# Token tables by one-hot products, adding scatters, and a refilled second expert stage

**Profile.** One profiled execution on the slowest core, in us unless ns is written; L12 is line 12 of the kernel. 1 busy time (PEld: TensorE's weight loads), 2 busy tenths in 40 slices (PEclk: granted clock), 3 DMA queues, 4 the chain that ended last, 5 costly groups with the idle time before them and its releaser, 6 DMA issues. The chain is left out here.

```text
span 1863.1 us, 35948 instructions
## 1 busy us (share of the span) xinstructions
PE 1671.5 (90%) x12171; PEld 991.8 (53%) x12171; DVE 1131.6 (61%) x1989; ACT 860.8 (46%) x1767; POOL 185.4 (10%) x279
## 2 busy tenths in 40 slices
PE   7999969999999989868958999369999999989697
PEld 3444425445444546436837888224444454456686
DVE  5677758888888847256530000368888888746211
ACT  2222217777777757313411111027777777746222
POOL 1312210000000010001030000310000000000000
PEclk9999979999999999988977999769999999999699
DMA  5577776434443320000097999443444344130242
GB/s 186 180 219 199 191 160 122 70 57 62 68 64 55 52 102 1 1 0 1 1 265 217 311 307 336 134 68 61 61 68 63 55 68 68 18 92 1 68 138 77
DMA packets 146011, 198.71 MB, mean 107 GB/s; under 512 B 26104, under 2 KB 119136, under 8 KB 139548
## 3 DMA queue, kind: packets, MB, share of 16 engines
q1 hardware_dynamic: 142324, 193.54, 43.6%
q0 software_dynamic: 1536, 2.17, 0.4%
q10 hardware_dynamic: 2064, 1.87, 0.3%
HBM read 159.08 MB, written 43.11 MB: 109 GB/s over the span
## 5 line engine op out<-in xcount | busy, mean ns | idle before, releaser
L1196 DVE TENSOR_REDUCE top<-ps 128x1 f32<-128x1024 f32 x512 | 603.4, 1219 | 82.8 <-PE ps L1086 69.7
L1184 ACT ACTIVATE probs<-ps 128x512 f32<-128x512 f32 x1024 | 558.4, 599 | 203.4 <-PE ps L1107 191.0
L1107 PE MATMUL ps<-qst,kst 105*128 105x256 bf16 x2048 | 353.5, 275 | 7.8 <-DVE qst L1208 2.8
L1086 PE MATMUL ps<-kst,qst 105*128 105x512 bf16 x1024 | 316.6, 393 | 34.8 <-POOL qst L1040 28.5
L1107 PEld LDWEIGHTS ps<-qst,kst 105*128 105x128 bf16 x2048 | 169.7, 99 | 228.1 <-ACT probs L1184 86.4
L1121 PE MATMUL ps_o<-probs,vst 128*32 128x256 f32 x4096 | 274.1, 385 | 2.3 <-ACT probs L1184 2.3
L1121 PEld LDWEIGHTS ps_o<-probs,vst 128*32 128x32 f32 x4096 | 106.8, 109 | 113.2 <-issue 51.3
L1086 PEld LDWEIGHTS ps<-kst,qst 105*128 105x128 bf16 x1024 | 90.0, 99 | 102.2 <-issue 59.8
L2037 PE MATMUL ps_h<-xe,wgu 128*128 128x80 f32 x1024 | 126.6, 285 | 3.2 <-DMA wgu<-in_L_ffn_wu_dram 1.5
L2037 PEld LDWEIGHTS ps_h<-xe,wgu 128*128 128x128 f32 x1024 | 123.4, 201 | 4.8 <-DMA wgu<-in_L_ffn_wu_dram 2.2
L486 PE MATMUL ps_k<-ctxT,wk 128*128 128x512 f32 x256 | 121.6, 597 | 1.3 <-DVE square_weights L651 1.3
(11 more groups left out here) (352 smaller groups left out, 1801.6 us busy)
## 6 DMA issues: line engine op xcount, KB each, us to landing
kst<-kd SPq DMA_DIRECT2D x384, 128.0 KB
kd<-kp SPq DMA_DIRECT2D x64, 384.0 KB, 2.9
wgu<-in_L_ffn_wg_dram SPq DMA_DIRECT2D x32, 512.0 KB, 4.8
wgu<-in_L_ffn_wu_dram SPq DMA_DIRECT2D x32, 512.0 KB, 6.5
wd<-in_L_ffn_wd_dram SPq DMA_DIRECT2D x32, 512.0 KB, 6.7
w<-in_L_ffn_w_dram SPq DMA_DIRECT2D x16, 1024.0 KB, 5.5
ctx_sb<-in_ctx_dram SPq DMA_DIRECT2D x16, 512.0 KB, 6.0
vd<-square_weights SPq DMA_DIRECT2D x16, 512.0 KB, 4.1
```

The lines of the kernel that those rows point to most:

```text
L1086: mm = pe.matmul(ps1[:, slot1(m, u), x * 512:(x + 1) * 512], qst[:, m, qt * P:(qt + 1) * P], kst[:, m, c * W1 + x * 512:c * W1 + (x + 1) * ...
L1107: mm = pe.matmul(ps2[:, SCORES2[u], x, :], kst[:, m, kt * P:(kt + 1) * P], qst[:, m, :], start=True, stop=True)
L1184: nc.scalar.activation(probs[:, u % SLOTS, :, :], ps2[:, SCORES2[u], :, :], ACT.Exp).then_inc(probs_ready, 1)
L1196: v.tensor_reduce(top[:, b, u // NC1, u % NC1:u % NC1 + 1], ps1[:, slot1(m, u), :], AX, ALU.max).then_inc(mx, 1)
```

**Starting point.**

| what | before |
|---|---|
| median of 3 runs | 1872.88 us |
| profiled execution, time / span | 1864.94 us / 1863.1 us |
| TensorE busy | 1671.5 us, 90% |
| VectorE busy | 1131.6 us, 61% |
| ScalarE busy | 860.8 us, 46% |
| GpSimd busy | 185.4 us, 10% |
| first expert stage, start / first expert product / end of the last sum | 931.7 / 985.2 / 1199.1 us |
| DMA in the span's slices from 978 to 1164 us | 217 to 336 GB/s, engines 70 to 90% busy or more |

**Task.**

```python
# layer 0: 32 experts in 8 groups, 4 per token, capacity 80, plus a shared expert
shared = silu(xf @ sg) * (xf @ su) @ sd
group_scores = l2norm(xf) @ l2norm(group_centroids).T          # 4 best of 8 groups
expert_scores = l2norm(xf) @ l2norm(expert_centroids).T + bias # 4 best in those groups
gates = softmax(top_scores)
pos = cumsum(onehot)[...] - 1; keep = pos < capacity           # place in the expert's buffer
buf[e, pos] = xf[token]
out_e = (silu(buf @ wg) * (buf @ wu)) @ wd
routed = zeros.at[token].add(out_e[e, pos] * gate * keep)
x = x + shared + routed
# layer 1: 8 experts, each chooses its 65 best tokens of every batch row
h = gelu(tokens @ w1 + b1); y = h @ w2 + b2
x = x.at[sel_idx].add(y * gate_vals)
```

**Change tried.** In the first stage, each expert's list of tokens and gates is now made by products of a one-hot matrix (token by slot) with a table of token number and gate (the gate in three bf16 parts), four experts at a time. GpSimd gathers the 80 rows of an expert by that list from a plain copy of the tokens in DRAM, four experts ahead, and scatters the weighed result with an addition into a DRAM copy of residual plus shared expert; each scatter waits for the one before. At the end the sum is read back. The router's weights, gate and up weights of the shared expert are loaded during the stage before, the shared expert's products stand between those of the routing, the expert loop is unrolled, and fewer loads of the next stage's values stand ahead of the loop, more inside it. That stage waits for the values of one batch row at a time. The zeroing of the old buffer at the kernel's start is gone. In the second stage the gather, turning and combination stand between the products up, the products down wait for each hidden block, and the mask is made earlier.

```diff
+                sp.dma_start(xrows.rearrange("(t p) d -> p t d", p=P), xn[:, :, :]).then_inc(rows_out, 16)
+                sp.dma_start(shd[:, :, :], inp["L0_ffn_sd"].rearrange("(c p) f -> p c f", p=P)).then_inc(shd_in, 16)
...
-                sp.wait_ge(scattered, 16 * NT * TOPK)
-                for e in range(XB):
-                    load_x(e)
+                sp.wait_ge(base_ready, 1)
+                sp.dma_start(yrows.rearrange("(t p) d -> p t d", p=P), dst[:, :, :]).then_inc(base_out, 16)
...
+                    if e % GE == GE - 1 and VSOON + e // GE < VLATE:
+                        next_cross.load_v(sp, VSOON + e // GE)
+                sp.wait_ge(y_added, 16 * E0)
+                sp.dma_start(dst[:, :, :], yrows.rearrange("(t p) d -> p t d", p=P)).then_inc(y_back, 16)
                 for part in range(VLATE, VPARTS):
                     next_cross.load_v(sp, part)
+                sp.wait_ge(y_back, 16)
...
+                def fetch(e):
+                    nc.gpsimd.indirect_dma_start(
+                        xr[:, e % XB, :], None, xrows, bass.IndirectOffsetOnAxis(token[:, e:e + 1], 0),
+                        bounds_check=N - 1, oob_is_err=False).then_inc(x_in[e % XB], 16)
...
+                for e in range(E0):
+                    if e + XB < E0:
+                        if (e + XB) % GE == 0:
+                            pool.wait_ge(slots_ready, (e + XB) // GE + 1)
+                        pool.wait_ge(x_turned, e + 1)
+                        fetch(e + XB)
+                    pool.wait_ge(y_copied, e + 1)
+                    if e:
+                        pool.wait_ge(y_added, 16 * e)
+                    nc.gpsimd.indirect_dma_start(
+                        yrows, bass.IndirectOffsetOnAxis(token[:, e:e + 1], 0), ye[:, e % 2, :], None,
+                        bounds_check=N - 1, oob_is_err=False, compute_op=ALU.add).then_inc(y_added, 16)
...
+                def table(j):
+                    pe.wait_ge(onehot_ready, j + 1)
...
+                    for i in range(GE):
+                        for t in range(NT):
+                            mm = pe.matmul(tab[:, i, :], onehot[:, j % 2, i, t, :], vals[:, t, GE * j + i, :],
+                                           start=(t == 0), stop=(t == NT - 1))
+                    mm.then_inc(tab_made, 1)
...
+                for e in range(E0):
+                    if e + 2 < E0:
+                        turn(e + 2)
+                    if e % GE == 1 and e // GE + 2 < NGROUP:
+                        table(e // GE + 2)
+                    if e + 1 < E0:
+                        up(e + 1)
+                    down(e)
...
+                    if e >= 2:
+                        act.wait_ge(y_added, 16 * (e - 1))
+                    nc.scalar.activation(ye[:, e % 2, :], ps_y[0:CAP0, e % 2, :], ACT.Copy,
+                                         scale=share[:, e:e + 1]).then_inc(y_copied, 1)
...
+                def one_hot(j):
+                    if j >= 2:
+                        dve.wait_ge(tab_made, j - 1)
+                    slots = bc(bc(pr.cf("iota")[:, 1:CAP0 + 1], 1, NT), 1, GE)
+                    here = bc(place[:, :, GE * j:GE * (j + 1)].rearrange("p t e -> p e t"), 3, CAP0)
+                    v.tensor_tensor(onehot[:, j % 2, :, :, :], slots, here, ALU.is_equal).then_inc(onehot_ready, 1)
+
+                def slots_of(j):
+                    dve.wait_ge(tab_made, j + 1)
+                    link(v.tensor_reduce(which[:, :], tab[:, :, 0:2], AX, ALU.add))
+                    link(v.tensor_scalar(token[:, GE * j:GE * (j + 1)], which[:, :], FAR, None, ALU.add))
+                    v.tensor_reduce(share[:, GE * j:GE * (j + 1)], tab[:, :, 2:NV], AX, ALU.add).then_inc(slots_ready, 1)
...
+                def between(e, b, place, f):
+
+                    before, after = place != "first", place != "last"
+                    if f == 1 and before:
+                        turn_y(e - 1, 1 - b)
+                    if f in (2, 3) and after:
+                        gather(e + 1, 1 - b, f - 2)
+                    if f in (4, 5) and before:
+                        combine(e - 1, 1 - b, f - 4)
+                    if f == 6 and after:
+                        turn_comb(e + 1, 1 - b)
...
                         mm.then_inc(h_made, 1)
-                    if place != "first":
-                        turn_y(e - 1, 1 - b)
-                    if place != "last":
-                        gather(e + 1, 1 - b)
-                    if place != "first":
-                        combine(e - 1, 1 - b)
-                    pe.wait_ge(h_done, FT1 * e + FT1)
+                        between(e, b, place, f)
...
                     if place == "first":
                         dispatch(1, 1, "second")
+                    if not (isinstance(e, int) and e >= E1 - 2):
+                        dispatch(e + 2, b, "")
                     dve.wait_ge(y_made, e + 1)
```

More of the change, by code:

```diff
@@ L318, in __init__ @@
         self.q_in = [pr.sem(st, f"q_stacks_in{c}") for c in range(C)]
-        self.aux_in, self.v_in = pr.sem(st, "q_aux_in"), pr.sem(st, "v_in")
+        self.aux_in = pr.sem(st, "q_aux_in")
+        self.v_in = [pr.sem(st, f"v_in{b}") for b in range(B)]
         self.n_aux = 16 * (3 if L == 0 else 1)
-        self.n_v = 16 * VPARTS
+        self.n_v = 16 * VPARTS // B
     def open_queries(self, st):
@@ L1842, in top_mask, with __init__, begin, experts0 @@
     link(v.tensor_tensor(sel, gt, eq, ALU.add))
-def experts0(pr, xn, xT, residual, dst, next_cross, ahead):
+class Experts0Start:
+    def __init__(self, pr, st):
+        self.pr = pr
+        self.cen = pr.sb(st, "cen", [G0 + E0, D])
+        self.bias = pr.sb(st, "ebias", [P, E0])
+        self.r_in, self.sh_in = pr.sem(st, "r_in"), pr.sem(st, "sh_in")
+    def begin(self, sp, gate_rows, up_rows):
+        inp = self.pr.inp
+        self.shg = [rows.rearrange("p (c f) -> p c f", c=C) for rows in (gate_rows, up_rows)]
+        sp.dma_start(self.cen[0:G0, :], inp["L0_ffn_group_centroids"]).then_inc(self.r_in, 16)
+        sp.dma_start(self.cen[G0:G0 + E0, :], inp["L0_ffn_expert_centroids"]).then_inc(self.r_in, 16)
+        sp.dma_start(self.bias[:, :], inp["L0_ffn_bias"].partition_broadcast(P)).then_inc(self.r_in, 16)
+        for i, name in enumerate(("L0_ffn_sg", "L0_ffn_su")):
+            sp.dma_start(self.shg[i], inp[name].rearrange("(c p) f -> p c f", p=P)).then_inc(self.sh_in, 16)
+def experts0(pr, start, xn, xT, residual, dst, next_cross, ahead):
     nc, inp = pr.nc, pr.inp
     R = G0 + E0
[L1850 to L1855, removed]
+    XB = 4
+    GE = 4
+    NGROUP = E0 // GE
+    NV = 5
+    FAR = 1024.0
+    VSOON, VLATE = 2, 9
+    cen, bias, shg = start.cen, start.bias, start.shg
+    xrows = nc.dram_tensor("expert_rows_in", [N, D], F32, kind="Internal").ap()
+    yrows = nc.dram_tensor("expert_rows_out", [N, D], F32, kind="Internal").ap()
     with ExitStack() as st:
@@ L1870, in experts0 @@
         a, b, count = sb("a", [P, NT, E0]), sb("b", [P, NT, E0]), sb("count", [P, NT, E0])
[L1871 to L1874, removed]
+        gate, rest, place = sb("gate", [P, NT, E0]), sb("rest", [P, NT, E0]), sb("place", [P, NT, E0])
+        vals = sb("vals", [P, NT, E0, NV], BF16)
+        onehot = sb("onehot", [P, 2, GE, NT, CAP0], BF16)
+        token = sb("token", [CAP0, E0], mybir.dt.uint32)
+        share, which = sb("share", [CAP0, E0]), sb("which", [CAP0, GE])
         xr = sb("xr", [CAP0, XB, D])
@@ L1895, in experts0 @@
-        sh_made, sh_silu, sh_h, sh_added, row_ready, scattered = (pr.sem(st, n) for n in (
-            "sh_made", "sh_silu", "sh_h", "sh_added", "row_ready", "rows_scattered"))
-        base_ready = pr.sem(st, "base_ready")
+        squares, roots, steps, cen_ready, cturned, scored, ex, sel_ready, placed = (pr.sem(st, n) for n in (
+            "squares", "roots", "steps", "cen_ready", "cturned", "scored", "expd", "sel_ready", "placed"))
+        shd_in, sh_made, sh_silu, sh_h, sh_added, base_ready = (pr.sem(st, n) for n in (
+            "shd_in", "sh_made", "sh_silu", "sh_h", "sh_added", "base_ready"))
@@ L1898, in experts0 @@
+        ids_ready, onehot_ready, tab_made, slots_ready, xr_cleared = (pr.sem(st, n) for n in (
+            "ids_ready", "onehot_ready", "table_made", "slots_ready", "xr_cleared"))
         x_turned, x_copied, h_made, silu_done, h_done, y_made, y_copied = (pr.sem(st, n) for n in (
             "x_turned", "x_copied", "h_made", "silu_done", "h_done", "y_made", "y_copied"))
-        gu_in, d_in, y_out = ([pr.sem(st, f"{n}{i}") for i in range(2)] for n in ("gu_in", "d_in", "y_out"))
+        rows_out, base_out, y_added = (pr.sem(st, n) for n in ("rows_out", "base_out", "y_added"))
@@ L1901, in experts0 @@
+        gu_in, d_in = ([pr.sem(st, f"{n}{i}") for i in range(2)] for n in ("gu_in", "d_in"))
         x_in = [pr.sem(st, f"x_in{i}") for i in range(XB)]
-        came_back = [pr.sem(st, f"came_back{t}") for t in range(NT)]
-        def experts(eng, body):
```

(220 more changed lines are left out.)

108 lines of the change are left out of this document (40 added, 68 removed).

**Effect.** Run time went down by 1.5%.

The change takes the median from 1874.78 to 1846.16 us (four runs each; 1840.93 to 1849.44 after): ratio 0.985, 95% interval 0.981 to 0.988, so 22 to 35 us less. The profiled execution of after took 1849.44 us.

| stretch (us) | before | after | forecast saving | traced saving |
|---|---|---|---|---|
| first stage, its first instruction to the first expert product | 53.5 | 36.7 | 20 + 5 | 16.8 |
| expert loop, first product to the start of the last result's copy | 186.7 | 214.6 | -10 | -27.9 |
| tail, from there to the next stage's first instruction on VectorE | 27.7 | 14.4 | 17 | 13.3 |
| from the last score of the second cross attention to the end (second expert stage) | 227.1 | 212.7 | 12 | 14.4 |

The account below looks back on a forecast made before the run. The prediction took the expert loop as nearly all products, at 5.44 us per expert. Its terms, 20 + 5 + 17 + 12 - 10 = 44 us saved, less a few for collisions, gave about 1832 us, range 1802 to 1866.

Parts of the forecast that it names:

- The first gather: First-stage entry: one gather of 80 rows needs 4 to 5 us, first expert product at about 965, 20 us saved.
- Five us more: First-stage entry: about 5 us more saved if TensorE no longer pauses before the first expert product.
- The loop at 5.44 us an expert: First-stage expert loop: nearly all products at 5.44 us per expert; tables, loads of values and adding scatters add 10 us.
- the way to a slower kernel: Expert loop: adding scatters set the pace, 7.3 us per expert, 60 us more, about 1890 us; chance of slower 0.07.
- The tail: First stage's end: one scatter, its landing and one read replace sixteen gathers, about 10 us instead of 27.5, 17 saved.
- The second expert stage: Second expert stage: fillers and the earlier mask recover up to 2.0 us for seven experts; 12 us counted.
- The two waits: Second expert stage: 1.12 us per expert for the dispatch mask; 24 products waiting for ScalarE, 3.69 us against 2.81.

**Why the prediction was partly right.**

The time, 1846 us, fell inside the range of 1802 to 1866, but only 28.6 of the 44 us forecast came. The gain comes from the second expert stage (12.2 us when it alone was changed) and from the entry and the tail of the first (16.8 and 13.3 us in the traces), less what the loop between them lost. The main cause of the shortfall is the loop over the 32 experts: it was forecast to cost 10 us more and cost 27.9 more (186.7 to 214.6 us), because each adding scatter waits for the one before to land. With two sums in DRAM, so that a scatter waits for the one two before it, the loop took 191.4 us and the kernel 1822.3, with all else as in the change but for one more write and one more read of 512 KB and an addition that moved from ahead of the loop to behind it.

- **The first gather, forecast to be used 4 to 5 us after its issue and to bring the first expert product to about 965 us.** Routing itself was early enough: the first gather started at 957.9. The step that failed is the size of the landing: the rows of the first gather were used 10.7 us after it started, and the fourth landed 8.5 us after issue. The first product came at 969.9, and the stretch gave 16.8 of 25 us. No packet of the gathers moved before 966 us, and SyncE's transfers took all of the DMA engines' time until then. That the keys, values and weights of the next stage, issued ahead of the gathers, held them up is therefore likely, but it wasn't tried.
- **Five us more because TensorE would no longer pause.** It paused 6.44 us, where before it was 6.89, and its first 32 products took 7.04 us as against 7.12. This gain did not come.
- **The loop at 5.44 us an expert, plus 10 us in all for tables, loads of values and adding scatters.** The tables were no trouble: with two sums and all six tables in the loop it is 4.7 us above before. What failed was to take the chain of scatters as hidden. Where one scatter was released by the landing of the one before, they follow at 6.9 us (median), above the 5.44 us of the products and the 5.8 us that an expert took on the mean with two sums. The prediction named this chain as the way to a slower kernel, at 7.3 us an expert throughout, 1890 us; the pace was nearly that, but it held for 22 of the 31 scatters behind the first. Behind three of the four long experts the chain had caught up, and the next scatters waited for results again.
- **What makes the chain slow** is two things together. With scatters that write and do not add (one execution) the pace is 5.8 us and the loop 189.2 us; with the seven loads of values moved behind the loop, 6.1 and 198.1. The first just keeps up with the experts, the second not quite, and experts of 8.4 and 9.8 us remain. By the trace the loads of values slow the gathers as well, though this was not tried alone: the four that TensorE paused for went out within 2 us of such a load and took 5.4 to 7.6 us to land, as against 4.1 to 4.5 for three that did not. The Trainium skill, "DMA: Bandwidth & Descriptors", section "Anatomy of one DMA — SWDGE (gpsimd) path", has a transfer's cost as about 2.0 us, mostly the confirmation of the write, plus its bytes at 436 GB/s, an estimate of 2.2 us for these 80 KB. The pace of 5.8 us with plain writes under weight traffic, and of 6.9 with additions, is far above it even without the 0.94 and 1.42 us of issue in it, and the measurement decides. The same page of the Trainium skill, section "Rules for kernel authors", asks that an accumulating transfer wait for the earlier one on the same bytes. With two buffers that order is kept, and no scatter in the loop was held up by it. Not tried: gathers further ahead than four experts, where before the rows were read eight ahead.
- **How 8 us of pauses became 27.** After TensorE paused 1.45 to 2.45 us for rows, the next expert ran at a mean granted clock of 0.53 to 0.69, near the lower level of 1.2 GHz, and that expert took 9.3 to 11.5 us from one SiLU to the next. With two sums the granted clock is 1.00 from 990 to 1160 us, where the change has 0.93. The Trainium skill, "TensorE: Matmul & The Clock Gate", section "HAM oscillation — how this bites in real kernels", tells of DMA waits that send the clock back to half before every stretch of work. This trace agrees in kind, at four of the 32 experts, with 6.56 us for products that take 3.73.
- **The tail, 27.5 to about 10 us.** The sum was back in time, at 1194.6, 10.1 us after the last product. But the tail, taken to the next stage, came to 14.4: the forecast left out that the stage ends only when SyncE has issued the seven loads of values behind the read-back, and the issuing ended at 1198.4. With fourteen loads there the issuing took 17.16 us, and the next stage began 0.5 us after it.
- **The second expert stage, 12 us.** The total was right: 12.2 us timed alone, 14.4 in the traces. An expert takes 11.55 us instead of 14.07, 2.5 us less where up to 2.0 was forecast. The two waits that were forecast to go did go: TensorE's for the mask, 1.1 us an expert, and those of the products up for ScalarE, 25 before and 3 after. They weren't tried apart.

The traced terms, 16.8 - 27.9 + 13.3 + 14.4, make 16.6 us, near the 15.5 of the two profiled executions; the timed medians lie 28.6 apart. How the other 12 us divide over the stretches stays open, so that the time came as near to the 1832 us forecast as it did is in part luck: the traced terms alone would have given about 1858.

**What to carry to other kernels.**

A serial chain of DMAs through DRAM has a pace of its own: compare its start-to-start time under the traffic of that stage with the work it hides behind, and where it is near, split it over two buffers. A short wait of TensorE is not paid at its length alone, since the work behind it can run at a lower clock: here 7.9 us of pauses cost 27. Loads issued behind the last transfer of a stage hold up its end if the same queue must finish issuing first.

**What the runs showed of the hardware.**

- An adding scatter of 80 rows of 1 KB took 1.42 us to issue on GpSimd, a plain one 0.94. Over the kernel, gathers included, the software queue moved 4608 packets with additions and 3072 without, for 2.18 and 2.17 MB.
- Pauses of 1.45 to 2.45 us were followed by a mean granted clock as low as 0.53 over the next 7 us (1167 to 1174 us).
- Fourteen load issues of 512 KB each kept SyncE for 17.16 us, 1.2 us each, where single loads of that size took 0.37 to 0.82 us in the loop.
